# Two long cross-attention layers: another opening order, four value units moved, key copies cut finer

## The diff under test

L2x keeps 28 value units from before the layer instead of 24 (KEPT). All four new ones are made in L0x (PASSING goes from 12 units to 16): two of chunk 0, which had stood in the opening of L2x, and one each of chunks 2 and 3, which had stood between pairs. The opening makes the query product first and takes the transposed queries in two halves, the second during the first pair. The first chunk's first key copies are issued pair by pair, 16 for each half instead of 4. Value units of the opening stand around and behind the first scores; where there are none (L2x) two key units stand there, and the other key units go two by two into the first pairs. In a pair with a value unit, the next pair's scores come ahead of the first transposes, and the value unit one turn earlier. The product of weights and values waits for the last turn's copy only ahead of the blocks that use it. The load of the kept values of chunk 0 goes into an earlier layer and that of the next layer's weights behind the key copies.

The diff, without ScalarE's side and the semaphores' names:

```diff
@@ -137,9 +137,9 @@
 
 EARLY = 1
 DECAYS_AT = 3 * NP
-KEPT = {"L2x": [4, 0, 2, 2, 7, 2, 7], "L3x": [0] * 7}
+KEPT = {"L2x": [6, 0, 3, 3, 7, 2, 7], "L3x": [0] * 7}
 DIRECT = {"L2x": 1, "L3x": 3}
-LATE = [(0, 2), (0, 3), (6, 5), (6, 6)]
+LATE = [(0, 4), (0, 5), (6, 5), (6, 6)]
 KEY_STEPS = [(hf, nb) for hf in range(KD) for nb in range(KEY_UNITS)]
 VALUE_STEPS = {"L2x": {0: 2, 2: 3, 3: 4, 4: 5, 6: 6}, "L3x": {j: j for j in range(VALUE_UNITS)}}
 RING = 3
...
@@ -160,13 +160,19 @@
         self.steps = VALUE_STEPS[layer]
         self.kept = KEPT[layer]
         self.values = range(self.kept[0] + DIRECT[layer], VALUE_UNITS)
-        units = [("K", 0, 0, nb) for nb in range(KEY_UNITS)] + [("V", 0, b) for b in self.values]
-        units += [("K", 0, 1, nb) for nb in range(KEY_UNITS)]
+        second = [("K", 0, 1, nb) for nb in range(KEY_UNITS)]
+        following = [("V", 0, b) for b in self.values] or second
+        if self.values:
+            self.opening, self.pending = [following[0:1], following[1:2], following[2:]], second
+        else:
+            self.opening, self.pending = [[], second[0:2], []], second[2:]
+        units = [("K", 0, 0, nb) for nb in range(KEY_UNITS)] + sum(self.opening, [])
         for m in range(PAIRS):
-            units += [("T", m, g) for g in range(3)] + [self.values_of(m)] + [("T", m, g) for g in range(3, TURNS)]
+            at = 2 if self.values_of(m) else 3
+            units += [("T", m, g) for g in range(at)] + [self.values_of(m)] + [("T", m, g) for g in range(at, TURNS)]
             if quad_turned(m) is not None:
                 units.append(("O", quad_turned(m)))
-            units.append(self.keys_of(m))
+            units += self.keys_of(m)
         units.append(("O", PAIRS // 2 - 1))
         self.units = [u for u in units if u]
         self.at = {u: i for i, u in enumerate(self.units)}
...
@@ -185,7 +191,12 @@
     def keys_of(self, m):
 
         c, j = divmod(m, NP)
-        return ("K", c + 1, *KEY_STEPS[j]) if c + 1 < NC else None
+        if c + 1 == NC:
+            return []
+        if c == 0 and self.pending:
+            units, n = self.pending + [("K", 1, *step) for step in KEY_STEPS], len(self.pending)
+            return units[2 * j:2 * j + 2] if j < n else units[n + j:n + j + 1]
+        return [("K", c + 1, *KEY_STEPS[j])]
 
     def emptied(self, u):
...
@@ -193,9 +204,11 @@
 
 
 HELD = [(c, b) for c in range(NC) for b in range(KEPT["L2x"][c])]
-PASSING = [(c, b) for c, b in HELD if b < 2]
-AFTER = [(c, b) for c, b in HELD if b >= 2 and (c, b) not in LATE]
-SPOTS = [u for u in HELD if u not in LATE]
+PASSED = [4, 0, 3, 3, 2, 2, 2]
+PASSING = [(c, b) for c, b in HELD if b < PASSED[c]]
+AFTER = [(c, b) for c, b in HELD if (c, b) not in PASSING + LATE]
+BESIDE = [u for u in PASSING if u[1] >= 2]
+SPOTS = [u for u in HELD if u not in LATE + BESIDE]
 FIRST_OUT = PASSING + AFTER[0:5]
 HELD_AT = 4480
...
@@ -524,7 +552,7 @@
                             if c >= 3:
                                 sp.wait_ge(s[f"{part}_summed"], (c - 2) * (KD if half else 1))
                                 held_so_far = sum(1 for h in PASSING if h[0] <= c - 3)
-                                if half == 0 and held_so_far:
+                                if held_so_far:
                                     sp.wait_ge(s["held_ready"], held_so_far)
                             dst = bufs[c % 3].rearrange("p (h n) -> p h n", h=2)[:, half]
                             sp.dma_start(dst, a["ctx_cols"][2 * c + half].rearrange("p k n -> p (k n)")) \
...
@@ -606,6 +618,12 @@
 
                             sp.wait_ge(s["s_ready"], 2 * (NP * (c - 1) + NP // 2 * (hf + 1) - 1) + half + 1)
                         part = slice(half * HC, (half + 1) * HC)
+                        if c == 0 and hf == 0:
+                            for j in range(HH // 2):
+                                for r in range(KEY_COPIES):
+                                    sp.dma_start(keys4[r::KEY_COPIES, j, part].bitcast(F32),
+                                                 keys_hl[j::HH // 2, r % 2, part].bitcast(F32))                                         .then_inc(s[f"rest_in{half}" if j else f"first_in{half}"], 16)
+                            return
                         for r in range(KEY_COPIES):
                             sp.dma_start(keys4[r::KEY_COPIES, hf * HH // 2:(hf + 1) * HH // 2, part].bitcast(F32),
                                          keys_hl[:, r % 2, part].bitcast(F32)).then_inc(s[f"keys_in{hf}{half}"], 16)
...
@@ -622,9 +640,11 @@
                             sp.wait_ge(s["mask_taken"], c)
                             load_mask(c)
                             if plan.kept[c]:
-                                load_held(c)
+                                load_held(layer, c)
                         load_keys(c, 0, 0)
                         load_keys(c, 0, 1)
+                        if c == 0 and i + 1 < len(layers):
+                            load_pack(layers[i + 1])
                         load_next_ctx(c, 0)
                         load_keys(c, 1, 0)
...
@@ -681,6 +701,8 @@
                     if prev:
                         need(sp, "dve", f"{prev}.end")
                     (load_first if layers[i + 1] in FF else load_quantised)(layers[i + 1])
+                    if layers[i + 1] == "L1f":
+                        load_held("L2x", 0)
                     if layers[i + 1] == "L0f":
                         sp.wait_ge(L["L0x"]["held_taken"], len(PASSING))
                         sp.wait_ge(L["L0x"]["after_taken"], 5)
...
@@ -933,8 +955,14 @@
                 def scores(m, half):
 
                     c, j = divmod(m, NP)
-                    if j % (NP // 2) == 0:
-                        pe.wait_ge(s[f"keys_in{j // (NP // 2)}{half}"], KEY_COPIES * 16 * (c + 1))
+                    if m == 0:
+                        pe.wait_ge(s[f"first_in{half}"], KEY_COPIES * 16)
+                    elif m == 1:
+                        pe.wait_ge(s[f"rest_in{half}"], 3 * KEY_COPIES * 16)
+                    elif j % (NP // 2) == 0:
+                        pe.wait_ge(s[f"keys_in{j // (NP // 2)}{half}"], KEY_COPIES * 16 * (c + (j > 0)))
+                    if m == NP // 2:
+                        need(pe, "dve", f"{layer}.q41")
                     if m or half:
 
                         pe.wait_ge(s["s_taken"], 4 * m + 2 * half)
...
@@ -968,14 +996,18 @@
                         else:
                             if plan.kept[c]:
                                 pe.wait_ge(s["held_in"], 16 * sum(1 for k in plan.kept[0:c + 1] if k))
-                            if plan.kept[c] < VALUE_UNITS:
+                            if plan.kept[c] < VALUE_UNITS and (c or plan.values):
                                 pe.wait_ge(s["t_act"], plan.emptied(("V", c, VALUE_UNITS - 1)))
-                    if m % 2 == 0 and m:
+                    if m == 0:
+                        need(pe, "act", f"{layer}.qT1")
+                    elif m % 2 == 0:
                         pe.wait_ge(s["o_taken"], m // 2)
                     pe.wait_ge(s["t_dve"], plan.emptied(("T", m, 4)))
-                    pe.wait_ge(s["t_act"], plan.emptied(("T", m, TURNS - 1)))
+                    pe.wait_ge(s["t_act"], plan.emptied(("T", m, TURNS - 2)))
                     for t in range(2 * TB):
                         i, b = divmod(t, TB)
+                        if t == 4 * (TURNS - 1):
+                            pe.wait_ge(s["t_act"], plan.emptied(("T", m, TURNS - 1)))
                         g = t % 4
                         at = (2 * (m % 2) + i) * P
                         last = mm(O2[32 * g:32 * g + 32, 1, at:at + P], vv[:, c % 2, b, j * 32:(j + 1) * 32],
...
@@ -990,38 +1022,42 @@
                     transposes(ring(plan, u), o_sb, 4).then_inc(s["t_ready"], 1)
 
                 need(pe, "dve", f"{layer}.xT")
-                for nb in range(KEY_UNITS):
+                done("pe", product(O2[:, 1, 0:D], xT, wq), f"{layer}.q_ps")
+                for nb in range(2):
                     key_unit(0, 0, nb)
-                done("pe", product(O2[:, 1, 0:D], xT, wq), f"{layer}.q_ps")
                 need(pe, "dve", f"{layer}.q")
-                for half in range(2):
-                    last = transposes(S4[:, half], work[:, BANK * (half + 1):BANK * (half + 2)], 4)
-                done("pe", last, f"{layer}.qT_ps")
-                for b in plan.values:
-                    value_unit(0, b)
-                need(pe, "dve", f"{layer}.q4")
-                for half in range(2):
-                    scores(0, half)
-                    for nb in (2 * half, 2 * half + 1):
-                        key_unit(0, 1, nb)
+                for half, bank in enumerate((S4[:, 0], O2[:, 1])):
+                    done("pe", transposes(bank, work[:, BANK * (half + 1):BANK * (half + 2)], 4), f"{layer}.qT_ps{half}")
+                for nb in range(2, KEY_UNITS):
+                    key_unit(0, 0, nb)
```

(131 more changed lines are left out.)

## The program it belongs to

```python
x = x + _L0_xattn_ref(_layernorm(x), ctx_1024, ...)      # L0x
...
q = _split_heads(Q @ Wq.T + bq)                          # L2x, _layernorm(x)
k = _split_heads(K @ Wk.T + bk)                          # ctx_1024
v = _split_heads(V @ Wv.T + bv)
scores = jnp.einsum('bhqd,bhkd->bhqk', q, k) * scale
scores = jnp.where(mask == 0, -jnp.inf, scores)
attn = jax.nn.softmax(scores, axis=-1)
out = jnp.einsum('bhqk,bhkd->bhqd', attn, v)
return out @ Wo.T + bo                                   # L3x: the same, an additive mask, no biases
```

## Baseline

| what | before |
|---|---|
| time, median of 3 runs | 1519.82 us (1518.78 to 1520.9) |
| profiled execution: its time, its span | 1516.09 us, 1514.3 us |
| TensorE, VectorE, ScalarE busy over the span | 95%, 64%, 63% |
| L2x pairs, 319 to 796 us: TensorE busy | 465.2 of 477 us |
| last pairs of L3x, 1375 to 1434 us: TensorE, ScalarE busy | 53.8 and 51.9 of 59 us |
| one half of one head's scores on VectorE, L1911 | 1.15 us |
| one head's exponential on ScalarE, L1424 | 1.79 us and 0.19 us to read its sum |
| L0x, TensorE waits for a context load at 14.7 us | 3.5 us |
| DMA share, 15 to 30 us; 60 to 80 us; 319 to 796 us | 1.02; 0.93; 0.41 |

### One profiled run, no edit

How to read it: one execution, slowest core, us unless ns; L and a number is a source line. 1 busy time by engine, 2 the same in 40 slices (tenths; PEclk the granted TensorE clock), 3 DMA queues, 4 the chain that set the end, 5 groups by cost and what they waited for, 6 DMA issues and landing times.

```text
span 1514.3 us, 34464 instructions
## 1 busy us (share of the span) xinstructions
PE 1435.3 (95%) x14200; PEld 1088.7 (72%) x14200; DVE 972.9 (64%) x1853; ACT 949.0 (63%) x1440; POOL 9.7 (1%) x22
## 2 busy tenths in 40 slices
PE   6899998899999999999998999999999999999879
PEld 5798987666777777777776976677776777777644
DVE  5622485587777787778875037767677776768632
ACT  3211243288787888788882127877778887778711
POOL 0000000000000000000000000000000000000000
PEclk9999999999999999999999999999999999999999
DMA  9966874673434355344405756433434343423356
GB/s 391 376 259 248 308 267 174 229 254 125 159 127 157 131 220 177 123 164 155 148 9 196 272 190 220 141 129 123 147 123 148 122 147 122 142 85 113 148 218 263
DMA packets 59339, 274.44 MB, mean 181 GB/s; under 512 B 6960, under 2 KB 7216, under 8 KB 52400
## 3 DMA queue, kind: packets, MB, share of 16 engines
q1 hardware_dynamic: 59184, 272.24, 49.0%
HBM read 163.03 MB, written 6.42 MB: 112 GB/s over the span
## 4 chain that ended last, share of the span: by engine, by line
PE 79%; DVE 8%; issue 5%; ACT 5%; DMA 2%; POOL 0%; SPq 0%; DVEq 0%; POOLq 0%; ACTq 0%
PE T L958 15%; PE O L981 9%; PE S L944 8%; PE S L733 8%; PE O L958 8%; PE T L916 6%; PE T L929 5%; PE O L916 3%; PE O L1332 3%; PE O L733 2%; ACT sc L1424 2%; PE S L1053 2%; DVE sc L1911 2%; PE O L929 2%; PE T L728 2%
## 5 line engine op out<-in xcount | busy, mean ns | idle before, releaser
L1911 DVE CUSTOM_DVE_ANT_0 sc<-S,mask_bias,small 128x896 f32<-128x896 f32 x336 | 377.5, 1149 | 35.2 <-PE S L944 35.1
L1424 ACT ACTIVATE sc<-sc,small 128x1792 f32<-128x1792 f32 x168 | 300.1, 1786 | 2.8 <-DVE small L1911 1.0
L1410 ACT ACTIVATE pT<-T 128x512 f32<-128x512 f32 x365 | 212.2, 598 | 84.4 <-PE T L958 84.2
L958 PE MATMUL T<-consts,sc 128*128 128x128 f32 x1558 | 235.1, 281 | 2.6 <-ACT sc L1424 1.6
L981 PEld LDWEIGHTS O<-pT,arena 128*32 128x32 f32 x6272 | 164.8, 110 | 74.9 <-issue 72.3
L958 PEld LDWEIGHTS T<-consts,sc 128*128 128x128 f32 x1558 | 169.9, 141 | 60.2 <-issue 39.2
L981 PE MATMUL O<-pT,arena 128*32 128x128 f32 x6272 | 194.4, 274 | 9.0 <-ACT pT L1410 9.0
L944 PE MATMUL S<-keys,q 64*128 64x512 f32 (+1 forms) x896 | 151.0, 414 | 10.0 <-DVE small L1911 9.6
L1877 DVE COPY pT<-T 128x512 f32<-128x512 f32 x152 | 104.9, 690 | 71.6 <-PE T L958 70.6
L1410 ACT ACTIVATE pT<-O 128x512 f32<-128x512 f32 x195 | 116.6, 598 | 50.0 <-PE O L958 49.9
L916 PE MATMUL T<-ctx_in,packs 128*128 128x448 f32 x316 | 131.7, 541 | 1.1 <-issue 1.1
(11 more groups left out here) (402 smaller groups left out, 1738.2 us busy)
## 6 DMA issues: line engine op xcount, KB each, us to landing
keys<-keys_hl SPq DMA_DIRECT2D x224, 448.0 KB, 4.4
ctx_in<-in_ctx_cols SPq DMA_DIRECT2D x46, 896.0 KB, 5.8
wide<-in_ctx_rows SPq DMA_DIRECT2D x14, 896.0 KB, 4.8
wide<-in_up_L0f SPq DMA_DIRECT2D x8, 1408.0 KB, 7.4
sc<-in_ctx_cols SPq DMA_DIRECT2D x10, 896.0 KB, 6.2
wide<-in_up_L2f SPq DMA_DIRECT2D x8, 1024.0 KB, 7.1
wide<-in_down_L2f SPq DMA_DIRECT2D x8, 1024.0 KB, 5.7
wide<-in_up_L3f SPq DMA_DIRECT2D x4, 2048.0 KB, 8.8
```

The lines of the kernel that those rows point to most:

```text
L958: last = nc.tensor.transpose(ring(plan, u)[:, t * P:(t + 1) * P], weights_of(2 * m + i)[:, b * P:(b + 1) * P], ident)
L1410: nc.scalar.activation(pT2[:, g * BANK:(g + 1) * BANK], ring(plan, u), ACT.Copy).then_inc(s["t_act"], 1)
L1424: nc.scalar.activation(weights_of(n), weights_of(n), ACT.Exp, bias=n_best[c % 2][:, h:h + 1], scale=-1.0, accum_out=l_new[c % 2][:, h:h + ...
L1911: V.tensor_tensor_reduce(weights_of(n)[:, i * HC:(i + 1) * HC], S4f[:, n % 2 * 2 * BANK:n % 2 * 2 * BANK + HC], mask_bias[:, i * HC:(i + 1 ...
```

## Expected

TensorE was taken to bound both long cross layers (busy 465.2 of 477 us across the L2x pairs). The terms 3.5 + 1 + 1.5 + 0.5 + 1 − 1 gave 6.5 us less, about 1513.5 us, range 1508.5 to 1519.5.

## Measured

Slower: a run takes 0.54% more time than it did.

The change made the kernel slower: 1528.03 us (1524.87 to 1530.39, 6 runs) against 1520.02 us (1518.38 to 1520.9, 6 runs) before, a ratio of 1.0054 with a 95% interval of 1.0044 to 1.0065. The profiled execution took 1528.01 us over a span of 1526.2 us.

The account below looks back on a forecast made before the run.

Parts of the forecast that it names:

- the price of an issue: Opening key copies: 0.35 us per quarter-size issue, second half's first copies some 7 us later, wait 1 to 2 us.
- The rival that the prediction named: Openings: issues keep 1.06 us, 20 delay second scores over 10 us (L2x), some 8 (L3x); about 1528 us; slower 0.14.
- Query first: Openings: closes the 1.64 and 1.56 us waits for replicated queries; in L3x values fill the softmax's time, 1.5 us gained.
- The softmax's open time: L2x opening: 1.15 us of VectorE and 2 us of ScalarE stand open, eating the 3.5 us to about 1.
- The split wait before the value products: Last chunk: gains nearly nothing, since an earlier product lengthens the softmax wait behind it; given 0.5 us.
- The order in pairs with a value unit: Pairs with a value unit: the new order of steps gains 1 us.
- The value units: Four move from L2x to L0x, about 1.75 us each: 3.5 us leave chunks 2 and 3, 3.5 us the opening.
- L0x's cost: End of L0x: two value units pushed to the end cost it about 1 us.

## Review

### Why the prediction was wrong

The forecast was 1513.5 us, faster; the kernel takes 1528.03 us, slower by 0.54%.

**The main cause.** The change issues the first chunk's first key copies as 32 DMAs of 112 KB instead of 8 of 448 KB, in each of the two long cross layers. One such issue takes SyncE 0.64 us, with the pause behind it, so the 32 take 20.4 us, and the copies that the second half of the first scores needs are issued only as numbers 17 to 20. TensorE waits for them 4.53 us in L2x and 7.33 us in L3x, and then runs for some microseconds at the 1.2 GHz level (granted clock 0.50, four score matmuls 1.11 us instead of 0.67). Cutting the same copies in two instead of four, with nothing else touched, turned the change from 0.54% slower into 0.27% faster (1514.08 us against 1519.63); cutting them in four in the old kernel, with nothing else touched, made that 0.59% slower (1529.15 us), there mostly by another wait, for room to write the next keys (4.02 us in L2x, 2.58 us in L3x).

The profiles place the loss in the openings. This is the time in us from the layer's start to its first product of weights and values:

| kernel | L2x | L3x |
|---|---|---|
| before | 31.04 | 34.57 |
| the change | 35.90 | 37.92 |
| the change, copies cut in two | 31.95 | 32.17 |
| the change, copies whole | 36.17 | 33.14 |
| before, copies cut in four | 37.96 | 38.04 |

The change's openings hold less work: two value units and one key unit fewer in L2x, three key units fewer in L3x, which is some 5 and 4.5 us by the durations before (an estimate). So they lose about 10 and 8 us, of which cutting the copies in two gives back 4.0 and 5.8 us.

**The step that failed** is the price of an issue: "I take 0.35 us each, so the second half's first copies are issued some 7 us after the first half's begin, with a wait of 1 to 2 us". It was 0.64 us, and 20 issues took 12.8 us. The forecast gave no row for its 0.35 us, and its sum has no term for the wait. The 1.06 us a copy of the kernel before is an average of two kinds of issues, as its first three show one by one:

```profile
294.97 0.63 SPq L610 DMA_DIRECT2D keys<-keys_hl  x1
295.64 0.59 SPq L610 DMA_DIRECT2D keys<-keys_hl  x1
296.28 1.73 SPq L610 DMA_DIRECT2D keys<-keys_hl  x1
```

So a copy of 448 KB is issued in some 0.6 us too, and only where the queue stands behind full DMA engines (a DMA share of 1.01 at 354 GB/s from 297 to 306 us) do most issues take longer, up to 1.73 us. 112, 224 and 448 KB have the same price of an issue, and cutting a copy saves nothing of it. What holds a row of copies is the slower of two things: with 112 KB it is issuing (175 GB/s, DMA share 0.46), with 224 KB still issuing, but the engines are nearly full (355 GB/s, share 0.91, from 305 to 310 us), and with 448 KB it is bandwidth (358 GB/s, share 1.03, from 301 to 306 us). The two meet, by an estimate from these numbers, near 0.64 us × 358 GB/s or some 230 KB. The Trainium skill (DMA: Bandwidth & Descriptors, Issuing engines are not separate DMA queues) says of the sequencer's time to initiate a DMA that it "is usually small relative to the DMA itself"; here it set the pace of the whole row of copies, with the DMA share at 0.46, though one copy still took 2.0 us from issue to landing.

**A term that was missing** is the clock. No loss of clock stood in the sum, though the forecast itself had TensorE idle in the openings. From the durations at half clock the change lost, by my estimate, about 2.3 us in L2x (the second scores 0.4 us, and the steps from 317.5 to 322.4 us 4.9 us instead of the 3.0 us that the same steps took at full clock in the run with whole copies and the old order of steps) and 3.1 us in L3x (two value units 2.7 us longer, the scores before them 0.4 us). Two key units of L2x were 1.9 us longer in all as well, but behind them TensorE waited for the copies anyway, so that only shortened this wait. The Trainium skill puts it as "the default state is throttled, and activity releases the throttle" (TensorE: Matmul & The Clock Gate, Part 1). The trace agrees: granted 1.00 from 295 to 300 us, ahead of the waits in L2x, and 0.50 from 315 to 320 us, behind them.

**The rival that the prediction named** came true in its outcome and not in the size of its step: it let an issue keep its 1.06 us and arrived at 1528 us. The waits were 4.53 and 7.33 us, not over 10 and 8; the lost clock adds its part, and so does time outside the two layers (6.1 us of the 11.9 us between the profiles). So the agreement of the two times is partly chance.

**Query first** closed the waits of 1.64 and 1.56 us for the queries, as forecast. In L2x it also moved the first scores to a point where their copies cannot be there: with whole copies they wait 4.86 us, with copies cut in two 2.05 us. The softmax's open time was forecast from 1.15 us and 2 us, and rightly: it is a wait of 3.17 us.

**The split wait before the value products** was put at 0.5 us, and rightly near nothing: the 9.0 us of waits that the profile of before shows there fell to 0.6 us, but the last eight pairs, from product to product, take 58.7 us before and 58.2 or 58.3 us after in either layer, since the wait for the softmax behind the product grew, in one pair from 0.34 to 0.92 us. That is 0.5 us a layer, 1 us in all.

**The order in pairs with a value unit** was put at 1 us and is worth 5.5 us (1.0050 against 1.0014 when it was put back). The forecast looked only for waits; the gain is 0.10 us in each of 48 pairs, in which, as their rows read, the scores no longer cut the transposes in two.

**The value units** that left L2x were priced at 7 us in all. The two of chunks 2 and 3 were priced rightly, at 3.5 us: with the old order of steps put back, the 40 pairs from the eighth to the forty-eighth product of L2x take 356.37 us against 359.73 us before, 3.4 us less. No run isolates the two of the opening. **L0x's cost** was put at 1 us. A GpSimd step at the start of the next layer stands at 46.37 and 47.24 us in the two profiles that leave L0x as it was, and at 47.32 to 48.32 us in the four that change it. That is 1.1 us between the means, but equal code differs by nearly as much.

### What to carry to other kernels

Before a transfer is cut to let its first part arrive sooner, read what holds an issue now, one issue at a time and not as the mean of a row: if size over time is the rate at which the DMA engines are full, a smaller piece is faster only down to the cost of one issue (here 0.64 us, which by my estimate the engines fill with about 230 KB), and every further cut delays what stands behind it in the queue; put what is waited for next at the front and cut no finer. A wait of a few microseconds on TensorE costs more than itself, because the work behind it may run at half clock. Where an engine is full and shows no waits, the order of kinds of instructions can still be worth time: count start to start, not only the brackets.

### What the runs showed of the hardware

- A copy from SBUF to SBUF over 32 destination partitions took SyncE 0.64 us to issue at 112 KB and at 224 KB. At 448 KB the first three took 0.61 to 0.63 us each, and the eight 1.05 us on average, as the engines were full.
- The issues' own row of the change, L2x opening, with the size of each and the median time from issue to landing, shows that a single small copy is quick (over the whole profile of before it is 4.4 us for 448 KB):

```profile
keys<-keys_hl SPq DMA_DIRECT2D x32, 112.0 KB, 2.0
```

- Equal code gets unequal clocks. In the change's profile the first product of L1a (8 instructions) took 4.50 us, and 2.82 us in that of before, and L3f took 3.1 us longer; the change left the instructions of both layers alone:

```profile
243.19 4.50 PE L755 MATMUL S<-packs,xT 128*128 128x512 f32 x8 [0.61 <-DVE xT L1735]
```

  The wait ahead of it is 0.61 us in both. The run with whole copies has the same code as the change up to that point, the load of kept values ahead of this product too, and took 2.82 us. The run with copies cut in two shows L3f the same 3.0 us longer and that with the old order of steps 1.1 us; the runs with whole copies and with the old kernel's copies cut do not. So some 5 us of the 11.9 us between the two profiles are no work of the changed lines. The run with copies cut in two has both, and its ten times lie in two groups some 5 us apart, which would fit; but only one execution was profiled. How much of this is in the medians stays open: the kernel before ranges over 4.5 us in 20 runs, with mean granted clocks from 0.991 to 0.997.
